# Expert mixer on one core: two early accumulate pairs moved behind the last scatter, a looser wait for the fifth buffer, and a loop written out

### Which function is being tuned?

```python
# x: (4, 2048, 256); E = 32 experts, K = 4 per token, cap = 1280 rows of an expert
xn = _layernorm(x)
s = recurrent_mixer(xn)                        # gate, scan over 2048 steps, output product
w, idx = _gate(xn, wg)                         # softmax, best 4 of 8 groups, best 4 experts
xe = xp[buf_tok].reshape(E, cap, DIM)          # rows of every expert, in token order
h = silu(einsum('ecd,edh->ech', xe, w1)) * einsum('ecd,edh->ech', xe, w3)
out = einsum('ech,ehd->ecd', h, w2) * buf_w.reshape(E, cap, 1)
y = zeros((N + 1, DIM)).at[buf_tok].add(out)[:N]
z = silu(xn @ sw1) * (xn @ sw3) @ sw2          # shared expert
return x + s * silu(y + z)
```

### Which lines change?

GpSimd issues all 16 scatters of the last group in a row, and then waits for the stores of z and issues the two adds of expert 0. VectorE keeps the number of fifth pairs at the start of each of the last four experts, and waits before it writes the buffer of a fifth pair by the number that belongs to the last use of that buffer, where it used the number of the expert before; the early experts wait by the adds of the pair whose buffer it was. Experts 12 to 19 are written out on VectorE and GpSimd, as 6 to 11, 20 and 21 are; TensorE, ScalarE and SyncE have the same program as before.

```diff
                 for t in range(GT):
-                    if g == GROUPS - 1 and t == GT - 1:
-                        pool.wait_ge(z_stored, 16 * (A_PAIRS - 1))
-                        pool.wait_ge(last_z_stored, 16)
-                        add_early(0)
-                        add_early(1)
                     for k in range(K):
                         pool.indirect_dma_start(
...
+            pool.wait_ge(z_stored, 16 * (A_PAIRS - 1))
+            pool.wait_ge(last_z_stored, 16)
+            add_early(0)
+            add_early(1)
...
-            for e in range(FIRST, CYCLE_START + CYCLE):
+            for e in range(FIRST, CYCLE_END + 2):
                 section(e, y_set(e), y_set(e - 1) if e > FIRST else None, set_uses(e - 1) + 1)
-            with pool.Fori(0, (CYCLE_END - CYCLE_START) // CYCLE - 1) as i:
-                for n in range(CYCLE):
-                    section(i * CYCLE + CYCLE_START + CYCLE + n, CYCLE_SETS[n], CYCLE_SETS[n - 1], i + 2)
-            for e in range(CYCLE_END, CYCLE_END + 2):
-                section(e, y_set(e), y_set(e - 1), set_uses(e - 1) + 1)
...
             def section(e, w_slot, home, waits, y_before=None):
-                ve.reg_mov(ahead_fifths, last_fifths)
-                ve.reg_mov(last_fifths, count.fifths_now())
+                for n in range(CYCLE - 1, 0, -1):
+                    ve.reg_mov(fifths_before[n], fifths_before[n - 1])
+                ve.reg_mov(fifths_before[0], count.fifths_now())
+                early_set = isinstance(e, int) and e < CYCLE_START + CYCLE - 1
+                behind = 1 if not isinstance(e, int) or e > CYCLE_END else 0 if e == FIRST else CYCLE - 1
...
-                    if slot == PAIRS:
-                        if isinstance(e, int) and e < CYCLE_START + CYCLE - 1 and e != FIRST + 1:
-                            ve.wait_ge(*waits(slot))
-                        free, landed = fifth_added, fifth_adds(ve.snap(ahead_fifths))
-                    else:
+                    if slot < PAIRS or early_set:
                         free, landed = waits(slot)
+                    if slot == PAIRS and early_set and e == FIRST:
+                        ve.wait_ge(free, landed)
+                    if slot == PAIRS and (not early_set or e == FIRST):
+                        free, landed = fifth_added, fifth_adds(ve.snap(fifths_before[behind]))
...
-            for e in range(FIRST, CYCLE_START + CYCLE):
+            for e in range(FIRST, CYCLE_END + 2):
                 section(e, (e + 1) % 2, y_set(e), lambda slot, e=e: free_wait(e, slot), FIRST - 2 if e == FIRST else None)
-            with ve.Fori(0, (CYCLE_END - CYCLE_START) // CYCLE - 1) as i:
-                for n, home in enumerate(CYCLE_SETS):
...
-            for e in range(CYCLE_END, CYCLE_END + 2):
-                section(e, (e + 1) % 2, y_set(e), lambda slot, e=e: free_wait(e, slot))
```

More of the change, by code:

```diff
@@ L2016, in pair @@
                 count.next(slot)
-            ahead_fifths, last_fifths = ve.alloc_register("dve_ahead_fifths"), ve.alloc_register("dve_last_fifths")
-            ve.reg_mov(ahead_fifths, 0)
-            ve.reg_mov(last_fifths, 0)
+            fifths_before = [ve.alloc_register(f"dve_fifths_before{n}") for n in range(CYCLE)]
+            for register in fifths_before:
+                ve.reg_mov(register, 0)
             def free_wait(e, slot):
@@ L2030, in free_wait @@
                 if slot == 0:
-                    return first_added, first_adds(e - (5 if e == CYCLE_START + CYCLE - 1 else 4 if e == CYCLE_END else 2))
+                    return first_added, first_adds(e - (CYCLE + 1 if e == CYCLE_START + CYCLE - 1 else CYCLE if e <= CYCLE_END else 2))
                 return added[y_set(e) // SET][slot], slot_adds(slot, set_uses(e))
@@ L2078, in _ @@
                 pair(PAIRS, 1, (FIRST - 2, SET_A + PAIRS, fifth_added, 32), slot=PAIRS)
-            for e in range(FIRST, CYCLE_START + CYCLE):
+            for e in range(FIRST, CYCLE_END + 2):
                 section(e, (e + 1) % 2, y_set(e), lambda slot, e=e: free_wait(e, slot), FIRST - 2 if e == FIRST else None)
-            with ve.Fori(0, (CYCLE_END - CYCLE_START) // CYCLE - 1) as i:
-                for n, home in enumerate(CYCLE_SETS):
-                    e = i * CYCLE + CYCLE_START + CYCLE + n
-                    section(e, (n + 1) % 2, home, lambda slot, e=e, home=home: (first_added, first_adds(e - CYCLE))
-                            if slot == 0 else (added[home // SET][slot], slot_adds(slot, i + (2 if home == SET_A else 1))))
-            for e in range(CYCLE_END, CYCLE_END + 2):
-                section(e, (e + 1) % 2, y_set(e), lambda slot, e=e: free_wait(e, slot))
             with ve.Fori(0, (E - CYCLE_END - 2) // 2) as i:
```

### What did one profiled run look like?

The page is one execution under the profiler, slowest core; times in us unless marked ns, Lnnn a source line. Parts: engine busy times, 40 slices in busy tenths (PEclk is TensorE's granted clock), DMA queues, the critical chain, the costliest instruction groups (busy, mean ns, idle before and its releaser), DMA issues.

```text
span 1063.5 us, 29638 instructions
## 1 busy us (share of the span) xinstructions
PE 996.5 (94%) x8031; PEld 949.1 (89%) x8031; DVE 775.2 (73%) x2475; ACT 548.7 (52%) x1039; POOL 727.3 (68%) x573
## 2 busy tenths in 40 slices
PE   8789999998989977999999998999999999999975
PEld 6788889898889976999999998999999999999932
DVE  6878888878788854767777675676777777767664
ACT  4767787787654432444444444444444444444444
POOL 4077777777777777778888885766666666666440
PEclk8989999999999998999999999999999999999987
DMA  9763434443476878989899988878798989878879
GB/s 254 221 215 137 142 142 142 148 143 137 142 246 214 244 208 172 212 164 176 162 195 205 182 165 173 199 154 199 157 198 197 209 185 197 165 142 176 222 204 349
DMA packets 179382, 199.31 MB, mean 187 GB/s; under 512 B 20769, under 2 KB 171090, under 8 KB 179282
## 3 DMA queue, kind: packets, MB, share of 16 engines
q1 hardware_dynamic: 124992, 126.70, 40.0%
q0 software_dynamic: 53696, 71.50, 35.4%
q10 hardware_dynamic: 594, 0.01, 0.0%
HBM read 96.89 MB, written 104.90 MB: 190 GB/s over the span
## 4 chain that ended last, share of the span: by engine, by line
PE 53%; DMA 3%; issue 2%; POOL 2%; DVE 1%; ACT 1%; DVEq 0%; POOLq 0%; SPq 0%; ACTq 0%
PE h L1088 11%; PE h L1090 11%; PE h L1089 10%; PE yb L1108 5%; PE yb L1106 5%; PE yb L1107 5%; PE xt L1072 5%; DMA y_sum<-y_more,y_idx 2%; POOL y_sum L899 2%; POOL slot_rows L921 0%; DVE s_all L2119 0%; DMA x_all<-slot_rows 0%; DMA w_hl<-y_sum 0%; DMA slot_rows<-x_all 0%; DVE s_all L2123 0%
## 5 line engine op out<-in xcount | busy, mean ns | idle before, releaser
L1088 PE MATMUL h<-xh,w_hl 128*128 (+1 forms) x1392 | 410.1, 295 | 4.7 <-DVE xl L1714 3.1
L1090 PE MATMUL h<-xl,w_hl 128*128 (+1 forms) x1392 | 393.3, 283 | 0.0
L1089 PE MATMUL h<-xh,w_hl 128*128 (+1 forms) x1392 | 392.0, 282 | 0.0
L1438 ACT ACTIVATE acth<-act 128x512 fp32r<-128x512 f32 x174 | 109.9, 632 | 334.9 <-PE yb L1108 289.7
L1088 PEld LDWEIGHTS h<-xh,w_hl 128*128 128x128 f32 x1392 | 263.5, 189 | 7.3 <-issue 6.6
L1089 PEld LDWEIGHTS h<-xh,w_hl 128*128 128x128 f32 x1392 | 263.7, 189 | 0.0
L1090 PEld LDWEIGHTS h<-xl,w_hl 128*128 128x128 f32 x1392 | 263.4, 189 | 0.0
L1724 DVE TENSOR_TENSOR actl<-act,acth 128x512 fp32r<-128x512 f32 x174 | 120.7, 694 | 173.1 <-ACT acth L1438 172.7
L1106 PE MATMUL yb<-w_hl,acth 128*128 128x256 f32 x692 | 197.6, 286 | 2.7 <-DVE actl L1724 0.5
L1108 PE MATMUL yb<-w_hl,actl 128*128 128x256 f32 x692 | 195.6, 283 | 0.0
L1107 PE MATMUL yb<-w_hl,acth 128*128 128x256 f32 x692 | 195.2, 282 | 0.0
(11 more groups left out here) (253 smaller groups left out, 1601.8 us busy)
## 6 DMA issues: line engine op xcount, KB each, us to landing
rows<-slot_rows SPq DMA_DIRECT2D x122, 289.0 KB, 3.9
raw<-L_ffn_w SPq DMA_DIRECT2D x99, 256.0 KB, 2.9
slot_rows<-rows SPq DMA_DIRECT2D x32, 289.0 KB
x_all<-L_attn_x SPq DMA_DIRECT2D x16, 512.0 KB, 6.8
x_all<-L_attn_x SPq DMA_DIRECT2D x32, 256.0 KB, 4.4
out<-s_all SPq DMA_DIRECT2D x32, 256.0 KB, 4.1
y_sum<-yw SPq DMA_DIRECT2D x31, 256.0 KB
x_all<-slot_rows SPq DMA_DIRECT2D x20, 289.0 KB, 4.2
```

Source lines behind the costliest of these rows:

```text
L1088: mm(out, high, xh[:, k, cols], start=(k == 0), stop=False)
L1089: mm(out, low, xh[:, k, cols], start=False, stop=False)
L1090: ins = mm(out, high, xl[:, k, cols], start=False, stop=(k == KD - 1))
L1438: av(acth[:, :], act[:, :], ACT.Copy).then_inc(acth_ready, 2)
```

### What were the times without the change?

| | |
|---|---|
| Time, median of 3 runs | 1065.22 us (1063.51 to 1071.57) |
| Profiled execution: its own time, span of its trace | 1065.27 us, 1063.5 us |
| Busy, share of the span | TensorE 94%, VectorE 73%, ScalarE 52%, GpSimd 68% |
| TensorE busy, granted clock, 380 to 420 us | 25.32 of 40 us, 0.83 |
| TensorE busy, granted clock, 420 to 580 us | 159.95 of 160 us, 1.00 |
| TensorE busy, granted clock, 640 to 650 us | 7.89 of 10 us, 1.00 |
| TensorE busy, granted clock, 650 to 660 us | 9.35 of 10 us, 0.83 |
| TensorE busy, granted clock, 660 to 980 us | 319.73 of 320 us, 1.00 |

### Did it help?

Run time went down by 1.0%.

The changed kernel took 1054.74 us, median of 4 runs (1053.97 to 1057.54), against 1065.85 us (1063.51 to 1071.57, 4 runs) for the kernel before: ratio 0.9896, 95% interval 0.9862 to 0.9930, so 1.0% faster. Measured a second time it took 1052.73 us (6 runs) against 1064.84 (19 runs): ratio 0.9874, 0.9840 to 0.9908. Single executions of one kernel differ by several us here, much of it from the first stage, so distances inside a trace are better compared than its absolute times.

The account below looks back on a forecast made before the run. TensorE was taken to bound the second stage, so only gaps could be won: 7.55 + 3.7 = 11.2 us, from 1065.2 to 1054.0, set at 1054.3 us for transfers that may meet; range 1051.5 to 1060.5.

Parts of the forecast that it names:

- first term: TensorE's 13.2 us wait for scattered rows: adds moved behind, the last scatter goes out 7.55 us earlier; wait falls to about 5.7.
- the rest of the chain as unchanged: Last scatter, its landing and the 3.74 us load: apart from the earlier issue, nothing in this chain changes.
- second term: TensorE's 2.6 us gap at 650 us, at VectorE's loop turn, plus some 1.1 us for twelve slow products: 3.7 us.
- the clock of 0.83: First products after the 650 us gap come every 0.21 us at this lower clock; twelve cost some 1.1 us more.
- no wait for an add binds: Exact waits for the fifth buffer take nothing off: no TensorE or VectorE wait in the rows ends on an add.
- had caught up by 413 us: GpSimd starts its next adds some 10 us further behind TensorE, but had caught up by then; buffers are reused far later.
- The way to the other side: VectorE's straight code stops four or more times, 3.7 us each, GpSimd's delay holds buffers: 1069 us; slower by over 1%: 0.04.

### Why was the prediction right, and where its reasoning was not?

**The total.** The prediction said 1054.3 us, by 7.55 us because the last scatter is issued that much earlier, and 3.7 us because a turn of VectorE's loop goes away. Measured were 1054.74 and, again, 1052.73 us. Two stops of TensorE went away or shrank, and that is the main cause of the gain: its wait for the last scattered rows, from 13.2 to 5.0 us in one trace and 7.1 in another, and a gap of 2.6 us at 650 us together with a stretch at half clock behind it. Made apart, the first (with the exact waits, which it needs) brought 6.3 us and the second 4.1. The chain from the last scatter was read rightly, and so was its being bound by GpSimd's order of issue.

**The size of the first term.** With the move and the exact waits but the old loop the kernel was 6.3 us faster (ratio 0.9941, 0.9919 to 0.9962, so 4.0 to 8.6 us), where 7.55 was said. The prediction took the rest of the chain as unchanged. The way from the issue of the last scatter to TensorE took 6.0 to 6.5 us in four traces with the adds in front and 7.2 to 8.1 in eight with them behind. What makes it longer is open.

**The second term.** With the loop alone written out the time fell by 4.1 us (0.9962, 0.9943 to 0.9981), and with VectorE's loop alone by 4.5 us. Said were 3.7. The twelve slow products behind the gap were priced rightly, though the clock of 0.83 that was named for them is a window's average; in their own stretch it was 0.50. In the changed kernel the windows around 650 us are full at clock 1.00. The turn costs because the body is long: the other loop of VectorE, remade with four experts a turn instead of two, had a stop of 5.83 us at its turn and the kernel took 1062.85 us instead of 1052.73, and written out in full it gained nothing. The Trainium skill ("Runtime: NRT & Kernel Launch", section "Instruction fetch mechanics") says that the instruction memory of most engines is a FIFO of 32 KiB, or 512 instructions, filled in blocks of 256, and that a taken branch whose target lies outside the two blocks stops the engine until the block is fetched. The traces agree: where VectorE ran 410 to 460 instructions in a body it stood 3.7 to 5.8 us at the turn, where it ran 207 it stood 0.9 us at most; and between 640 and 660 us, around the turn, the profile's queue for instructions moved 4 packets before the change and 2 after it. What lengths between the two do was not tried.

**The step that failed: that no wait for an add binds.** The prediction said that the exact waits for the fifth buffer take nothing off, and that GpSimd, sent some 10 us back, had caught up by 413 us. This was wrong, and the total came out right only because the change holds all three parts, the exact waits with them. With the adds moved but the old waits kept the kernel took 1067.57 us, 2 us more than before (ratio 1.0025, 1.0003 to 1.0046). With one old wait put back into the changed kernel, at the fifth pair of expert 8, it took 1065.83 us, 11 to 13 us above the changed kernel. That wait asked for the add of expert 6's fifth pair, which the buffer did not need. In the kernel before it was passed with 5.2 us to spare, so no row of waits showed it. The move ate that margin from both sides: VectorE came 7.1 us earlier, and the add landed 7.3 us later, because GpSimd took the adds of expert 0 after the scatters and then waited for them to land. VectorE stood 9.4 us and TensorE 9.0, and with the lower clock behind it 11.3 us of work were missing.

**The misreading behind it.** In the kernel before GpSimd's timeline has this row:

```profile
412.69 1.55 POOL L899 DMA_INDIRECT y_sum<-x_all,y_idx  x1 [1.70 <-DVE x_all L1991]
```

GpSimd is idle for 1.70 us with VectorE named as what ended it, and that was read as GpSimd having no work left. The add is the seventh since 400 us, the first of expert 2, which by the code also waits for adds of expert 1 to land (those of its first two pairs had landed at 411.78 us). By the semaphore on which VectorE counts its results, eleven pairs stood ready for GpSimd by then. An engine that has run out of work and one that waits in its own order look alike in this row, and only counting the adds tells them apart.

**The way to the other side.** As the strongest way to a slower kernel the prediction named written-out code that stops at the experts' borders and buffers that GpSimd's delay holds, together 1069 us. Held buffers are what the move brings alone, at 1067.57 us; the written-out code stopped nowhere for more than 0.9 us from 411 to 980 us.

### What carries over to other kernels?

Before a change that sends one engine ahead and another back, look also for the waits between the two that are passed with little to spare: print when the awaited work landed and when the waiting engine came, since here 5.2 us of margin hid a wait that cost 11 us of work once it was eaten. Take the landing from the semaphore that is waited on: a row of the timeline that names the same tensors can mean another add, and by such a row the margin here seemed to be 7.6 us. A wait that asks for more than its buffer needs costs nothing until then, so make it exact together with such a move. Where an engine stops for nothing at the turn of a long loop body, shorten or write out that loop first; short bodies can be left as they are.

### What did the runs show of the hardware that was not expected?

- One turn back over a body of four experts (410 to 460 instructions run) left VectorE idle for 3.7 us at one place and for 5.8 us at another. GpSimd's turn over 175 instructions took 0.25 us.
- The last of sixteen indirect scatters issued in a row took 3.0 to 4.4 us to land, and 2.5 to 2.7 us where adds had been issued before the last four.
- Behind the gap before the last rows TensorE's granted clock was 0.5 of full: after 5.0 us of waiting ten products came at 0.21 us instead of 0.12, after 7.1 us twelve, and after 3.6 us of waiting, with small products ahead of it, 24 did. Without a wait the clock stayed at 1.00. So a gap filled in part won nothing.
- 190 products of 128 columns, in a row, took 10.78 us, or 0.057 us each, with the clock at 1.00.
